# A graph-attention block on Trainium2: a new order of the pieces on all four compute engines, and new PSUM banks

### What is the reference?

```python
# x: [32, 256, 256] f32, adj: [256, 256]; H = 4 heads, F = O = 256
def gat_heads(x, adj, W, a):                     # W: [H,F,O], a: [H,2O]
    Wh = einsum('bnf,hfo->bhno', x, W)
    e = (Wh @ a[:, :O])[..., :, None] + (Wh @ a[:, O:])[..., None, :]
    e = where(e > 0, e, 0.01 * e)
    e = where(adj > 0, e, -1e9)
    return softmax(e, -1) @ Wh
h   = elu(gat_heads(x, adj, W_heads, a_heads))   # heads put side by side: [B,N,1024]
out = elu(gat_heads(h, adj, W_out, a_out))       # one head, K = 1024
y   = relu(out @ w1 + b1) @ w2 + b2 + out
result = layernorm(x + layernorm(y) * gamma + beta)
```

### Which lines change?

The instructions, their operands (but for the bank numbers), the semaphores and the waits inside the pieces stay as they are. The lists of the pieces on GpSimd, TensorE, ScalarE and VectorE have a new order, and nearly all tiles after the first projections have a new bank. SyncE's list is unchanged. The parts below are those of the start and of the end.

```diff
 BANK = {
...
-    ('t', 0, 3): 1, ('w', 0, 3): 1, ('f2', 0): 6, ('z2', 0): 7, ('t2', 0): 5, ('o', 0): 6, ('g', 0): 7, ('r', 0, 0): 6,
...
+    ('a', 0): 0, ('a', 1): 1, ('wh', 0, 0): 2, ('a', 2): 3, ('a', 3): 4, ('wh', 0, 1): 5, ('wh', 0, 2): 0,
+    ('wh', 0, 3): 1, ('f', 0): 0, ('wh', 1, 0): 2, ('f', 1): 1, ('z', 0, 0): 2, ('z', 0, 1): 3, ('z', 0, 2): 4,
+    ('wh', 1, 1): 5, ('z', 0, 3): 1, ('f', 2): 3, ('wh', 1, 2): 0, ('wh', 1, 3): 6, ('wh', 2, 0): 0, ('t', 0, 0): 3,
...
         @block.gpsimd
-            wheads_lo(1), wheads_lo(2), wheads_lo(3), xt_lo(1), u_lo(), xt_lo(2), wout_lo(0), wout_lo(1), norm(0, 0)
-            norm(0, 1), norm(0, 2), wout_lo(2), norm(0, 3), xt_lo(3), bias_rows(0), norm(1, 0), wout_lo(3)
+            wheads_lo(1), wheads_lo(2), wheads_lo(3), xt_lo(1), u_lo(), bias_rows(0), bias_rows(1), bias_rows(2)
+            xt_lo(2), wout_lo(0), wout_lo(1), wout_lo(2), norm(0, 0), norm(0, 1), norm(0, 2), xt_lo(3), norm(0, 3)
...
         @block.tensor
-            project(0, 3), f_rows(0), project(1, 0), f_rows(1), scores(0, 0), scores(0, 1), scores(0, 2)
-            project(1, 1), scores(0, 3), f_rows(2), project(1, 2), project(1, 3), project(2, 0), transpose(0, 0)
-            scores(1, 0), scores(1, 1), project(2, 1), transpose(0, 1), scores(1, 2), attend(0, 0), project(2, 2)
-            scores(1, 3), transpose(0, 2), attend(0, 1), transpose(0, 3), attend(0, 2), f_rows(3), transpose(1, 0)
+            project(0, 3), project(1, 0), f_rows(0), f_rows(1), project(1, 1), project(1, 2), scores(0, 0)
+            scores(0, 1), scores(0, 2), scores(0, 3), project(1, 3), project(2, 0), f_rows(2), project(2, 1)
+            scores(1, 0), scores(1, 1), project(2, 2), transpose(0, 0), project(2, 3), transpose(0, 1)
+            transpose(0, 2), attend(0, 0), transpose(0, 3), attend(0, 1), attend(0, 2), transpose(1, 0), attend(0, 3)
...
-            project_out(3, 1, 2), project_out(3, 0, 3), attend_out(1), project_out(3, 1, 3), ffn_in(0), g_open(1)
-            f2_rows(3), r_open(0, 0), r_open(0, 1), transpose2(2), ffn_out(0, 0), ffn_out(0, 1), scores2(3), ffn_in(1)
-            attend_out(2), g_open(2), r_open(1, 0), r_open(1, 1), transpose2(3), ffn_out(1, 0), ffn_out(1, 1)
+            project_out(3, 0, 2), project_out(3, 0, 3), project_out(3, 1, 2), project_out(3, 1, 3), attend_out(1)
+            f2_rows(3), g_open(0), ffn_in(0), g_open(2), r_open(0, 0), scores2(3), transpose2(2), g_open(1)
+            r_open(0, 1), ffn_out(0, 0), ffn_out(0, 1), ffn_in(1), attend_out(2), r_open(1, 1), r_open(1, 0)
+            transpose2(3), ffn_out(1, 0), ffn_out(1, 1), r_open(2, 0), attend_out(3), ffn_in(2), r_open(2, 1)
...
         @block.scalar
-            project_hi(0, 1), u_hi(), project_hi(0, 2), project_hi(0, 3), f_hi_(0), xt_hi(2), wout_hi(0)
-            project_hi(1, 0), leaky(0, 0), leaky(0, 1), f_hi_(1), leaky(0, 2), exps(0, 0), wout_hi(1)
+            project_hi(0, 1), project_hi(0, 2), u_hi(), project_hi(0, 3), project_hi(1, 0), f_hi_(0), wout_hi(0)
+            wout_hi(1), f_hi_(1), xt_hi(2), project_hi(1, 1), project_hi(1, 2), leaky(0, 0), leaky(0, 1), leaky(0, 2)
...
         @block.vector
-            project_lo(0, 0), project_lo(0, 1), masks(), f_split(0), factors(0, 0), factors(0, 1), factors(0, 2)
-            factors(0, 3), factors(0, 4), project_lo(0, 2), logits(0, 0), project_lo(0, 3), f_split(1), logits(0, 1)
-            project_lo(1, 0), logits(0, 2), factors(1, 0), recip(0, 0), project_lo(1, 1), logits(0, 3), factors(1, 1)
-            factors(1, 2), factors(1, 3), recip(0, 1), factors(1, 4), recip(0, 2), f_split(2), pt_lo(0, 0)
-            project_lo(1, 2), logits(1, 0), logits(1, 1), recip(0, 3), w12_hi(), project_lo(1, 3), pt_lo(0, 1)
+            project_lo(0, 0), project_lo(0, 1), project_lo(0, 2), project_lo(0, 3), project_lo(1, 0), f_split(0)
+            factors(0, 0), factors(0, 1), factors(0, 2), factors(0, 3), w12_hi(), factors(0, 4), f_split(1)
+            project_lo(1, 1), project_lo(1, 2), logits(0, 0), logits(0, 1), logits(0, 2), logits(0, 3), factors(1, 0)
...
-            recip2(2), o_elu(1), v_lo(3, 0), g_lo(0), f2_split(3), factors2(3), stats1(0, 0), pt2_lo(2), stats1(0, 1)
-            aggr1(0, 0), logits2(3), aggr1(0, 1), scale1(0, 0), v_lo(3, 1), add_res(0, 0), scale1(0, 1), recip2(3)
+            f2_cols(3, 0), recip2(2), f2_cols(3, 1), v_lo(3, 0), v_lo(3, 1), f2_split(3), factors2(3), o_elu(1)
+            g_lo(0), pt2_lo(2), logits2(3), stats1(0, 0), stats1(0, 1), aggr1(0, 0), aggr1(0, 1), scale1(0, 0)
```

More of the change, by code:

```diff
@@ L401, in rstd2 @@
                                         ALU.pow).then_inc(rs2_done, 1)
-            wheads_lo(1), wheads_lo(2), wheads_lo(3), xt_lo(1), u_lo(), xt_lo(2), wout_lo(0), wout_lo(1), norm(0, 0)
-            norm(0, 1), norm(0, 2), wout_lo(2), norm(0, 3), xt_lo(3), bias_rows(0), norm(1, 0), wout_lo(3)
[L405 to L408, removed]
+            wheads_lo(1), wheads_lo(2), wheads_lo(3), xt_lo(1), u_lo(), bias_rows(0), bias_rows(1), bias_rows(2)
+            xt_lo(2), wout_lo(0), wout_lo(1), wout_lo(2), norm(0, 0), norm(0, 1), norm(0, 2), xt_lo(3), norm(0, 3)
+            wout_lo(3), norm(1, 0), norm(1, 1), w12_lo(0), h_lo(0, 0), residual(0), h_lo(0, 1), residual(1)
+            h_lo(0, 2), h_lo(0, 3), residual(2), norm(1, 2), w12_lo(1), norm(1, 3), residual(3), norm(2, 0)
+            norm(2, 1), h_lo(1, 0), norm(2, 2), h_lo(1, 1), norm(2, 3), h_lo(1, 2), h_lo(1, 3), h_lo(2, 0)
+            h_lo(2, 1), norm(3, 0), norm(3, 1), norm(3, 2), h_lo(2, 2), norm(3, 3), h_lo(2, 3), norm2(0), h_lo(3, 0)
             h_lo(3, 1), norm2(1), h_lo(3, 2), o_lo(0), norm2(2), o_lo(1), rstd1(0, 0), rstd1(0, 1), rstd2(0, 0)
-            o_lo(2), rstd1(1, 0), rstd2(0, 1), rstd1(1, 1), rstd2(1, 0), rstd1(2, 0), rstd2(1, 1), rstd1(2, 1)
+            rstd2(0, 1), o_lo(2), rstd1(1, 0), rstd1(1, 1), rstd2(1, 0), rstd1(2, 0), rstd1(2, 1), rstd2(1, 1)
             rstd2(2, 0), rstd1(3, 0), rstd1(3, 1), rstd2(2, 1), rstd2(3, 0), rstd2(3, 1)
@@ L617, in _ @@
[L617 to L626, removed]
@@ L627, in _ @@
-            project_out(2, 0, 2), scores2(1), transpose2(0), attend(3, 3), project_out(2, 0, 3), project_out(2, 1, 2)
-            project_out(2, 1, 3), project_out(3, 1, 0), attend_out(0), project_out(3, 0, 0), f2_rows(2)
-            project_out(3, 0, 1), transpose2(1), project_out(3, 0, 2), project_out(3, 1, 1), g_open(0), scores2(2)
-            project_out(3, 1, 2), project_out(3, 0, 3), attend_out(1), project_out(3, 1, 3), ffn_in(0), g_open(1)
-            f2_rows(3), r_open(0, 0), r_open(0, 1), transpose2(2), ffn_out(0, 0), ffn_out(0, 1), scores2(3), ffn_in(1)
@@ L632, in _ @@
-            attend_out(2), g_open(2), r_open(1, 0), r_open(1, 1), transpose2(3), ffn_out(1, 0), ffn_out(1, 1)
-            attend_out(3), ffn_in(2), g_open(3), r_open(2, 0), r_open(2, 1), r_open(3, 0), ffn_out(2, 0)
-            ffn_out(2, 1), ffn_in(3), r_open(3, 1), ffn_out(3, 0), ffn_out(3, 1)
+            project(0, 3), project(1, 0), f_rows(0), f_rows(1), project(1, 1), project(1, 2), scores(0, 0)
+            scores(0, 1), scores(0, 2), scores(0, 3), project(1, 3), project(2, 0), f_rows(2), project(2, 1)
@@ new lines, in _ @@
+            scores(1, 0), scores(1, 1), project(2, 2), transpose(0, 0), project(2, 3), transpose(0, 1)
+            transpose(0, 2), attend(0, 0), transpose(0, 3), attend(0, 1), attend(0, 2), transpose(1, 0), attend(0, 3)
+            project(3, 0), project_out(0, 1, 0), project(3, 1), scores(1, 2), scores(1, 3), attend(1, 0)
+            project_out(0, 1, 1), scores(2, 0), scores(2, 1), project_out(0, 1, 2), f_rows(3), project_out(0, 1, 3)
+            transpose(1, 1), project_out(0, 0, 0), scores(2, 2), scores(2, 3), project_out(0, 0, 1), transpose(1, 2)
@@ new lines, in _ @@
+            attend(1, 1), transpose(1, 3), project_out(0, 0, 2), project_out(0, 0, 3), project(3, 2), transpose(2, 0)
+            transpose(2, 1), attend(1, 2), attend(1, 3), project_out(1, 0, 0), project_out(1, 1, 0), attend(2, 0)
+            attend(2, 1), transpose(2, 2), f2_rows(0), project_out(1, 0, 1), transpose(2, 3), scores(3, 0)
+            scores(3, 1), project_out(1, 1, 1), scores(3, 2), project_out(1, 1, 2), project_out(1, 1, 3)
+            scores(3, 3), project_out(1, 0, 2), project_out(1, 0, 3), attend(2, 2), scores2(0), project_out(2, 1, 0)
@@ new lines, in _ @@
+            project(3, 3), attend(2, 3), transpose(3, 0), project_out(2, 1, 1), transpose(3, 1), project_out(2, 0, 0)
+            attend(3, 0), attend(3, 1), f2_rows(1), transpose(3, 2), project_out(2, 1, 2), transpose(3, 3)
+            project_out(2, 0, 1), scores2(1), project_out(2, 0, 2), project_out(2, 0, 3), project_out(2, 1, 3)
+            transpose2(0), attend(3, 2), attend(3, 3), f2_rows(2), project_out(3, 1, 0), project_out(3, 1, 1)
+            project_out(3, 0, 0), project_out(3, 0, 1), scores2(2), transpose2(1), attend_out(0)
@@ new lines, in _ @@
```

(99 more changed lines are left out.)

3 lines of the change are left out of this document (added), and 28 rows, old and new, of the table BANK.

### What does the profiler show before the change?

How to read it: one execution, slowest core, us unless ns; L and a number is a source line. 1 busy time by engine, 2 the same in 40 slices (tenths; PEclk the granted TensorE clock), 3 DMA queues, 4 the chain that set the end, 5 groups by cost and what they waited for, 6 DMA issues and landing times.

```text
span 127.9 us, 2665 instructions; the slowest of 8 cores (126.0 to 127.9 us)
## 1 busy us (share of the span) xinstructions
PE 115.8 (91%) x834; PEld 108.9 (85%) x834; DVE 104.1 (81%) x340; ACT 101.1 (79%) x251; POOL 82.8 (65%) x108
## 2 busy tenths in 40 slices
PE   6799799999999999999999999999999997997500
...
DVE  6779669999799777799849888749497998999960
...
## 3 DMA queue, kind: packets, MB, share of 16 engines
...
## 4 chain that ended last, share of the span: by engine, by line
PE 80%; DVE 8%; ACT 4%; DMA 3%; issue 2%; DVEq 0%; ACTq 0%
PE bank L429 41%; PE bank L526 18%; PE bank L500 5%; PE bank L444 5%; PE bank L490 3%; DMA x_buf<-in_x_t 3%; DVE bn L1115 2%; PE bank L438 2%; PE bank L550 2%; DVE bank L1109 1%; DVE bank L1100 1%; DVE bn L1088 1%; ACT raw_a L811 1%; PE bank L591 1%; ACT raw_b L768 1%
## 5 line engine op out<-in xcount | busy, mean ns | idle before, releaser
L368 POOL TENSOR_TENSOR ht_lo<-elu_w,ht_hi 128x512 fp32r<-128x512 f32 x15 | 19.3, 1293 | 9.0 <-ACT ht_hi L639 9.0
L354 POOL TENSOR_TENSOR att<-att,inv 128x512 f32<-128x512 f32 x16 | 17.1, 1076 | 6.3 <-DVE inv L968 6.3
L429 PE MATMUL bank<-pt_hi,proj_hi 128*128 128x256 f32 x64 | 18.8, 294 | 0.0
L526 PE MATMUL bank<-wo_hi,ht_hi 128*128 128x256 f32 x64 | 18.6, 291 | 0.0
L526 PE MATMUL bank<-wo_lo,ht_hi 128*128 128x256 f32 x64 | 18.1, 282 | 0.0
L526 PE MATMUL bank<-wo_hi,ht_lo 128*128 128x256 f32 x64 | 18.1, 282 | 0.0
L429 PE MATMUL bank<-pt_lo,proj_hi 128*128 128x256 f32 x64 | 18.0, 281 | 0.0
L429 PE MATMUL bank<-pt_hi,proj_lo 128*128 128x256 f32 x64 | 18.0, 281 | 0.0
L707 ACT ACTIVATE att<-att,negmax 128x256 f32<-128x256 f32 x32 | 16.0, 513 | 0.0
L982 DVE SCALAR_TENSOR_TENSOR elu_w<-bank,elu_w 128x512 f32<-128x512 f32 x16 | 11.0, 684 | 3.5 <-ACT elu_w L731 3.3
L960 DVE CUSTOM_DVE_ANT_0 att<-bank,mask 128x256 f32<-128x256 f32 x32 | 12.1, 417 | 1.6 <-PE bank L500 0.8
...
## 6 DMA issues: line engine op xcount, KB each, us to landing
...
out_y<-raw_a SPq DMA_DIRECT2D x8, 128.0 KB, 1.9
raw_a<-in_w SPq DMA_DIRECT2D x1, 512.0 KB, 7.3
...
```

The costliest lines, as they stand in the source:

```text
L354: nc.gpsimd.tensor_tensor(att[:, s, :, :], att[:, s, :, :], inv[:, s, :].unsqueeze(2).broadcast_to([P, NC, N]), ALU.mult).then_inc(probs_d ...
L368: nc.gpsimd.tensor_tensor(flat(ht[1][:, s, :, :]), elu_w[:, (i - 1) % ELU_SLOTS, :], flat(ht[0][:, s, :, :]), ALU.subtract).then_inc(h_lo_ ...
L429: mm = nc.tensor.matmul(ps, lhs(a, i), rhs(b, i), start=(start and i == 0 and j == 0), stop=(last_stop and i == n - 1 and j == 2))
L526: mm = nc.tensor.matmul(ps[:, 0:O], ht[s][:, slot, oc, mc * P:(mc + 1) * P], wo[t][:, k, :], start=(k == 0 and j == 0), stop=(k == KC - 1 ...
```

### How fast was the old version?

| | before |
|---|---|
| time | 129.1 us |
| profiled execution | 129.67 us; spans of the cores 126.0 to 127.9 us |
| TensorE (PE) busy | 115.8 us, 91% of the span, granted clock 0.98 |
| VectorE (DVE) busy | 104.1 us, 81% |
| ScalarE (ACT) busy | 101.1 us, 79% |
| GpSimd (POOL) busy | 82.8 us, 65% |
| chain that ended last | PE 80%, DVE 8%, ACT 4%, DMA 3%, issue 2% |

### Faster or slower?

Run time went up by 4.6%.

The kernel takes 1.0464 times the time before (95% interval 1.0434 to 1.0494): 129.0 us became 134.4 to 135.4 us in the runs that are compared, about 6 us more. Seven of the eleven runs, that of the profile among them, took over 1.5% longer than the fastest and are left out of this ratio; the median of all eleven is 136.63 us.

What follows compares the result with a forecast made beforehand. The prediction took TensorE's list, gapless from 20 to about 104 us, as the bound. From 129.1 us, start +1.5, middle +0.4 and tail -1.1 gave about 129.9 us, range 127.5 to 133.0.

Steps and rivals of the forecast that it cites:

- start: First 20 us and the first scores and logits on TensorE: removed wait against two new gaps, about +1.5 us in sum.
- middle: Stretch where the other engines are nearly full: new small gaps on TensorE, +0.3 to +0.5 us.
- tail: End, set by VectorE: last split, factors and v_lo leave its busy stretch before the layer norms, about 1.5 us, counted -1.1.
- the gap at the fourth score tile: TensorE at scores(0, 3), from about 21.3 us, waits for load, cast, factor and split until 22.7 us: 1.4 us.
- removed wait: TensorE's wait ahead of f_rows(0), 0.67 us, goes because project(1, 0) is moved ahead: -0.7 us.
- second gap: TensorE at transpose(0, 0), whose bank waits for f_split(2): estimated at 0.5 to 1 us.

### Why was the prediction wrong?

Forecast were 129.9 us, with 127.5 to 133.0 us as the range and 0.66 for a change within 2%; the kernel takes 1.046 times the 129.0 us of before, 134.4 to 135.4 us. The forecast was 0.8 us more (start +1.5, middle +0.4, tail -1.1); measured were about 6 us more: 3.1 us by the early cast, 2.5 us by VectorE and GpSimd meeting, and some 0.5 us that stay open.

The main cause of the slowdown is that VectorE's list now has the cast of the w1 and w2 weights ahead of a factor and a split that TensorE's fourth score tile needs, and the load of these weights lands only then. Moving that one cast back brought the changed kernel from 1.0464 to 1.0227 times the time before; moving that one cast forward in the kernel before, with nothing else touched, made it 1.0415. The second cause, of nearly the same size, is that VectorE's factor operations and GpSimd's large operations now fall on the same moments. With three GpSimd pieces (h_lo, residual, w12_lo) cut to 2 columns, which leaves correction terms out of the result but keeps every matmul, the rest of the loss went (1.0227 to 1.0003), while the same cut gave the kernel before only 0.3 points (0.9968).

**The wait for the load: right place, wrong size.** The prediction named the gap at the fourth score tile and its chain (load, cast, factor, split), and the trace after has just these instructions one behind the other. It put the gap at 1.4 us: the load was to land at 21.2 us, 7.3 us after its issue, which was one core of one run, and TensorE to arrive at 21.3 us. In the profiled execution (137.38 us) the load took 7.2 to 9.6 us over the cores, and the gap was 1.4 us on the best core and 4.2 us on the worst. On core 0, with 4.2 us, the load landed at 22.7 us, 1.5 us later than forecast, and TensorE had arrived at 20.2 us, 1.1 us earlier. The 1.4 us of the best core (core 3) agree with the forecast by luck: landing (19.9 us) and arrival (20.1 us) were both more than 1 us early. The time is that of the slowest core of eight, so the slowest landing counted. Even in the kernel before the same load took 6.9 to 8.5 us over the cores; this spread could have been read, and would have given a gap of up to 2.6 us.

**What the gap does to the clock: a step that was missing.** TensorE's granted clock was 1.00 before the gap; behind 3.2 to 4.2 us without work it was 0.50, that is 1.2 GHz in place of 2.4 GHz, for several us (0.50 for the whole stretch of 25 to 30 us on core 0), and it was 1.00 throughout where the gap was 1.4 or 2.1 us. By the Trainium skill, page "TensorE: Matmul & The Clock Gate", section "What's actually happening", the clock gate has just two levels, 1.2 and 2.4 GHz, set by how busy the engine has been; the traces agree, with stretches at 0.50 and 1.00. With 20 matmuls that compute nothing put into the gap the clock stayed at 1.00 on all cores and the ratio fell from 1.0464 to 1.0396, 0.9 us, even though work was added; as the two intervals all but touch, that size is uncertain. So the load's wait and the clock together cost the 3.1 us that moving the cast gave back, against the 0.7 us net (a gap of 1.4 less a removed wait of 0.7) of the prediction. The removed wait gave little: 0.94 us ahead of the first logit rows went on core 0, but 0.34 us appeared ahead of the projection that was moved there. By 20 us TensorE had lost 5.0 us after and 5.2 us before, a difference smaller than that between the cores of one run (5.0 to 7.1 us before). The second gap that was forecast, at the first transpose, was there on the two cores without the long wait, with 0.5 us.

**The middle: the term that was wrong in kind.** It was put at +0.3 to +0.5 us, as small gaps of a tight schedule, with every instruction taken at its duration of before. Durations were not kept. The 20 factor operations of VectorE took 13.5 us of busy time in place of 8.8 (core 0), because more of them now ran beside operations of GpSimd: 13 of the 20 met none before, 7 after. On core 0 GpSimd had four h_lo and three residual pieces close together from 42.7 to 52.1 us with w12_lo and another residual right behind, and ten of the factors stood between 47.9 and 60.5 us. Two factors that need 0.39 us each took 1.98 us beside two h_lo. VectorE was then busy without a break from 45 to 60 us (core 3), and TensorE lost 2.4 to 3.0 us in the middle (core 0 of the changed kernel, and of the one with the cast late, where VectorE had no idle time from 44 to 60 us). The cost of this meeting, worked out against the kernel before with the same light GpSimd, is 1.9 points, 2.5 us. This is what the Trainium skill says on the page "SBUF — State Buffer", section "Who interferes with whom": VectorE and GpSimd share a pair of SBUF ports, taken as a whole by whoever comes first, and a tensor_scalar from SBUF to SBUF can need it. The traces agree in that a factor ran until GpSimd's operation ended (at 53.39 and 53.23 us).

**The tail: about half of the gain came.** It was put at -1.1 us. From the first matmul of the first feed-forward product to VectorE's last operation, the kernel before took 122.90 - 96.18 = 26.7 us on core 0; the changed one took 127.42 - 101.28 = 26.1 us on core 3, and the other cores differ from these by less than 0.1 us. That is 0.6 us, and two transposes, some 0.2 us by their pipelined time, now lie ahead of it. VectorE was freed of the last split, factors and v_lo as said, but a shift of one column, 0.15 us when alone, took 1.18 us beside GpSimd's o_lo (core 3). VectorE had no break around it, so the 1.0 us delayed all that followed; that this is what was missing of the gain is read from the trace and was not tested.

```profile
111.86 1.30 POOL L374 TENSOR_TENSOR ot_lo<-raw_b,ot_hi 128x512 fp32r<-128x512 f32 x1
```

```profile
111.59 0.15 DVE L1131 SCALAR_TENSOR_TENSOR shift<-mv,rs 128x1 f32<-128x1 f32 x1
...
112.00 1.18 DVE L1131 SCALAR_TENSOR_TENSOR shift<-mv,rs 128x1 f32<-128x1 f32 x1
```

Without both causes the new order is still no better than the old: with the light GpSimd and the cast late it took 130.77 us, the old order with the light GpSimd 130.19 us. Which of the remaining moves make that 0.6 us stays open. Nor do the runs separate whether the new banks or the order of the pieces make the small waits for a bank (0.5 us for f_sp on cores 3 and 5).
